# Layer 1 of a graph network: GpSimd's gather program written out for 49 blocks, with indices read from the edge table

**Profiler page.** How to read it: one execution, slowest core, us unless ns; L and a number is a source line. 1 busy time by engine, 2 the same in 40 slices (tenths; PEclk the granted TensorE clock), 3 DMA queues, 4 the chain that set the end, 5 groups by cost and what they waited for, 6 DMA issues and landing times. The chain is left out here.

```text
span 1969.7 us, 37823 instructions
## 1 busy us (share of the span) xinstructions
PE 1468.9 (75%) x10165; PEld 1095.6 (56%) x10165; DVE 1014.3 (51%) x3262; ACT 947.9 (48%) x2310; POOL 1047.0 (53%) x1151
## 2 busy tenths in 40 slices
PE   0166659999999999999999993485665656656555
PEld 0155537777777777777777773243343433434434
DVE  4899935555555555555555554155344343343344
ACT  0299947676676766766667661021111111111144
POOL 0388844454454444544544434666666666666600
PEclk9999999999999999999999997687777777777766
DMA  1277643544544445445455443232222222222169
GB/s 34 72 167 167 143 113 90 131 121 116 130 108 124 131 105 130 121 115 131 108 124 133 104 117 74 36 67 54 54 47 53 48 53 53 47 53 53 26 199 324
DMA packets 435913, 200.77 MB, mean 102 GB/s; under 512 B 382585, under 2 KB 408710, under 8 KB 435866
## 3 DMA queue, kind: packets, MB, share of 16 engines
q1 hardware_dynamic: 343384, 142.00, 27.6%
q0 software_dynamic: 28224, 32.57, 9.6%
q10 hardware_dynamic: 64258, 25.65, 4.8%
HBM read 131.49 MB, written 55.79 MB: 95 GB/s over the span
## 5 line engine op out<-in xcount | busy, mean ns | idle before, releaser
L827 POOL DMA_INDIRECT fast_gathered<-h_table,fast_gather_i x441 | 439.8, 997 | 486.1 <-PE bank L969 320.3
L1186 POOL DMA_INDIRECT fast_gathered<-h_neighbours_table,fast_index_i x441 | 425.9, 966 | 197.7 <-issue 186.1
L1086 ACT ACTIVATE fast_h<-bank,b_s 128x384 f32<-128x384 f32 (+1 forms) x490 | 299.1, 622 | 177.1 <-PE bank L996 133.8
L1247 PE MATMUL node_sums<-twice,fast_self_rows 128*64 128x128 f32 x784 | 134.8, 412 | 257.4 <-DMA fast_gathered<-h_neighbours_table,fast_index_i 252.9
L1278 ACT ACTIVATE fast_z_in<-node_sums 128x512 f32<-128x512 f32 x49 | 29.3, 597 | 528.2 <-PE node_sums L1253 331.2
L1247 PEld LDWEIGHTS node_sums<-twice,fast_self_rows 128*64 128x64 f32 x784 | 116.6, 215 | 297.0 <-issue 297.0
L1093 ACT ACTIVATE fast_h<-fast_h 128x384 f32<-128x384 f32 (+1 forms) x490 | 263.7, 558 | 0.0
L1005 PE MATMUL bank<-fast_h,w_s 128*128 128x384 f32 (+1 forms) x490 | 236.1, 564 | 3.2 <-issue 2.0
L1253 PE MATMUL node_sums<-fast_hot,fast_gathered 128*64 128x256 f32 (+1 forms) x980 | 217.0, 437 | 19.4 <-issue 19.3
L1232 DVE BATCH_NORM_STATS2 z_stats<-z_t (+1 forms) x48 | 33.3, 694 | 376.2 <-ACT z_t L1289 247.0
L859 DVE TENSOR_TENSOR fast_message<-bank,b_s 128x192 f32<-128x192 f32 x147 | 52.5, 357 | 316.9 <-PE bank L1025 217.5
(11 more groups left out here) (237 smaller groups left out, 2519.5 us busy)
## 6 DMA issues: line engine op xcount, KB each, us to landing
fast_local<-local_rows SPq DMA_DIRECT2D x49, 576.0 KB
h_neighbours_table<-fast_h_rows SPq DMA_DIRECT2D x49, 320.0 KB
fast_self_rows<-h_neighbours_table SPq DMA_DIRECT2D x49, 320.0 KB
h_table<-prep_normed ACTq DMA_DIRECT2D x49, 256.0 KB, 2.7
fast_own_rows<-h_table SPq DMA_DIRECT2D x49, 256.0 KB
fast_own_cols<-h_cols SPq DMA_DIRECT2D x49, 256.0 KB
x_plus_h<-fast_total SPq DMA_DIRECT2D x49, 256.0 KB
finish_resid<-x_plus_h SPq DMA_DIRECT2D x49, 256.0 KB
```

The lines of the kernel that those rows point to most:

```text
L827: pool.indirect_dma_start(gathered[slot][:, j * D:(j + 1) * D], None, h0_t, bass.IndirectOffsetOnAxis(ap=gather_i[q][:, n:n + 1], axis=0))\
L1086: A(to[at][:, 0:w], psum[:, 0:w], ACT.Exp, bias=b_s[:, :]).then_inc(done, 1)
L1186: pool.indirect_dma_start(gathered[q][:, c * MW:(c + 1) * MW], None, h1_t, bass.IndirectOffsetOnAxis(ap=index_i[q][:, c:c + 1], axis=0))\
L1247: nc.tensor.matmul(banks[6 + q % 2][h * D:(h + 1) * D, k * P:(k + 1) * P], self_rows[q][:, at:at + D], twice[:, :], start=(k == 0), stop=F ...
```

**Old kernel.**

| what | us |
|---|---|
| time, median of 3 runs (1935.30 to 1936.89) | 1936.12 |
| span of the profiled execution | 1969.7 |
| first start of a layer 1 gather, from the start of the span | 1203.4 |
| last start of a layer 1 gather | 1862.9 |
| busy in the span: PE / DVE / ACT / POOL | 1468.9 / 1014.3 / 947.9 / 1047.0 |
| layer 1 gathers, busy (441 of 966 ns) | 425.9 |

**Computes.**

```python
h = relu(layernorm(x))
neigh = segment_sum(h[src], dst, num_segments=n)   # gather rows by edge, sum by target node
z = h + neigh
z = relu(z @ W1 + b1) @ W2 + b2
z = relu((z - mean(z, 0)) * rsqrt(var(z, 0) + 1e-5) * gamma + beta)
x = x + h + z
```

**Patch.** GpSimd's program of the stage no longer uses `rounds`. A Python loop writes all 49 blocks out, each gather has a constant address and takes its 128 indices from the column of `far_src` itself. The four small index buffers, the copies into them and the semaphore `index_ready` go, as does GpSimd's own wait on `gather_done`. The programs of the other engines are as before.

```diff
--- before.py
+++ after.py
@@ -1136,8 +1136,6 @@
                         act.preload_act_table_set(EXP_LN_SET)
                         rounds(act, unit_stages(order, LAG), BLOCKS, 2)
 
-        COPIED = 3
-
         def edges1():
 
             cuts = []
@@ -1150,7 +1148,6 @@
 
                 s = phase_semaphores(ph, "fast1")
 
-                index_i = t("index_i", [128, CT], RING, I32)
                 gathered = t("gathered", [128, CT * MW], RING)
                 hot = t("hot", [128, CT * HW])
                 self_rows = t("self_rows", [128, SUBS * MW], RING)
@@ -1158,9 +1155,9 @@
                 marks_twice = t("marks_twice", [128, SUBS * 2 * SLOTS])
                 equal, equal_pair = t("equal", [128, CT * SLOTS], 1)[0], t("equal_pair", [128, SUBS * SLOTS], shifts + 1)
                 gather_done, self_loaded = ([s(f"{n}_{i}") for i in range(RING)] for n in ("gather_done", "self_loaded"))
-                (index_ready, hot_ready, nodes_summed, z_in_ready, pre_done, hid_ready, post_done,
+                (hot_ready, nodes_summed, z_in_ready, pre_done, hid_ready, post_done,
                  z_ready, stats_done, matched, doubled, paired) = (s(n) for n in (
-                     "index_ready", "hot_ready", "nodes_summed", "z_in_ready", "pre_done",
+                     "hot_ready", "nodes_summed", "z_in_ready", "pre_done",
                      "hid_ready", "post_done", "z_ready", "stats_done", "matched", "doubled", "paired"))
                 with nc.Block("edges1") as block:
                     @block.sync
@@ -1174,20 +1171,17 @@
 
                     @block.gpsimd
                     def _(pool):
-                        def gather(b, q, turn):
-                            wait_from(pool, gather_done[q], 16 * CT * turn, passed_pool)
-                            wait_from(pool, nodes_summed, b - RING + 1, passed_pool)
-                            wait_from(pool, matched, b - RING + 1, passed_pool)
-                            for n in range(CT // COPIED):
-                                nc.gpsimd.tensor_copy(index_i[q][:, n * COPIED:(n + 1) * COPIED],
-                                                      far_src[:, bass.ds(b * CT + n * COPIED, COPIED)]).then_inc(index_ready, 1)
-                                hold(pool, index_ready, CT // COPIED * b + n + 1, passed_pool)
-                                for c in range(n * COPIED, (n + 1) * COPIED):
-                                    pool.indirect_dma_start(
-                                        gathered[q][:, c * MW:(c + 1) * MW], None, h1_t,
-                                        bass.IndirectOffsetOnAxis(ap=index_i[q][:, c:c + 1], axis=0))\
-                                        .then_inc(gather_done[q], 16)
-                        rounds(pool, [(0, gather)], BLOCKS)
+                        for b in range(BLOCKS):
+                            q = b % RING
+                            if b >= RING:
+                                pool.wait_ge(nodes_summed, b - RING + 1)
+                                pool.wait_ge(matched, b - RING + 1)
+                            for c in range(CT):
+                                tile = b * CT + c
+                                pool.indirect_dma_start(
+                                    gathered[q][:, c * MW:(c + 1) * MW], None, h1_t,
+                                    bass.IndirectOffsetOnAxis(ap=far_src[:, tile:tile + 1], axis=0))\
+                                    .then_inc(gather_done[q], 16)
 
                     @block.vector
                     def _(dve):
```

**Forecast.** GpSimd's gathers were taken to bound layer 1: 551 us of gathers plus 6 + 5 us of allowances bring the stage from 660 to about 562 us, a gain of 98, everything else staying; forecast 1838 us, range 1824 to 1862.

**After the run.** New time over old: 0.9498, so faster.

The changed kernel takes 1839.66 us (median of 4 runs, 1837.56 to 1840.79) against 1935.71 us before (4 runs, 1935.17 to 1936.89): the ratio is 0.9498, 95% interval 0.9485 to 0.9512, a gain of 96 us.

The account below looks back on a forecast made before the run.

Parts of the forecast that it names:

- GpSimd sets the pace, and TensorE and VectorE can follow: Layer 1: GpSimd's gathers set the pace, 13.5 us a block; TensorE needs 8.1, so it and VectorE could follow faster gathers.
- A gather every 1.25 us is left: GpSimd in layer 1, after the change: 441 gathers 1.25 us apart, 551 us in all, 11.25 us a block.
- Two late stops for the longer straight code, and 0.1 us a block for the waits that stay, 11 us: GpSimd's written-out stage: 6 us for two stops where code arrives late, plus 5 us for remaining waits.
- The stage takes 660 us before: Layer 1 before the change: 441 gathers start between 1203.4 and 1862.9 us, 659.5 us, one per 1.499 us.
- Copies, waits and the loop's bookkeeping go together for up to 109 us: GpSimd in layer 1: removing 147 copies, their 147 waits and the loop's own bookkeeping gives at most 109 us.
- The way to end slower, gathers that take 0.27 us longer when their indices come from the wide table: Gathers reading the wide edge table's columns: 0.27 us longer each, 119 us in all, time 1946 us; a small chance.

**Why the prediction was right, and which steps of it missed.**

The main cause: GpSimd's own instructions set the pace of layer 1, and each of the 147 index copies held it up, 0.21 us by the copy and the wait for it and, for the 120 copies in the loop, 0.54 us more by a counting semaphore increment behind that wait. (The helper for waits adds this increment where the awaited value is no constant, so only in the loop.) That gives 147 x 0.21 + 120 x 0.54 = 31 + 65 = 96 us, and the measured gain is 1935.71 - 1839.66 = 96.05 us.

- **GpSimd sets the pace, and TensorE and VectorE can follow: right.** TensorE went from 60 to 67 us busy in 100 us and still waited for gathered rows. With one gather in nine left out of the changed kernel and TensorE's and VectorE's work kept, the time fell from 1839.66 to 1772.19 us.
- **A gather every 1.25 us is left: right.** The starts are 1.259 us apart. The trace shows no idle beyond 0.31 us between two gathers of the stage.
- **Two late stops for the longer straight code, and 0.1 us a block for the waits that stay, 11 us: missed, too large.** The written-out stage takes 554.1 us, 4 us above 440 spacings of 1.25 us, and holds no stop. The price was read from a stop of 2.92 us on entering the loop, which belonged to that one execution: a second profile of the kernel before has no such stop. No row stood behind the 0.1 us a block; in the changed kernel no wait at the head of a block adds to the idle of 0.31 us. The instruction queue moved 30 packets and 0.25 MB, against 28 and 0.23 before. The Trainium skill, "Runtime: NRT & Kernel Launch", section "Instruction fetch mechanics", says that the sequencer fetches ahead in sequence and that crossing a block of code is mostly hidden; this trace agrees, with no idle over 0.31 us in 554 us of straight code.
- **The stage takes 660 us before: missed by 8 us.** The profile was of a long execution; a second one of the same kernel has 651.8 us from the first gather to the last. The difference is two stops of the first, the one of 2.92 us and one of 4.91 us ahead of it, in written-out code, which the prediction did not take out of its base; what made them is not shown. This error and the allowance above, each about 8 us, cancel: the forecast was a gain of 98 us in the stage, measured are 97.7. That the forecast time of 1838 us lies so close to the measured 1839.66 us is in part luck.
- **Copies, waits and the loop's bookkeeping go together for up to 109 us: the size was right (97.7 us in the stage), but the loop's turn has next to no part in it.** With the loop kept and one copy of nine indices in place of three of three, the kernel took 1870.37 us, 67 of the 96 us. With all blocks written out, constant addresses and the three copies put back it took 1870.41 us. Adding only the increment to that brought it to 1949.72 us. Copies at constant addresses inside the loop left it at 1936.8 us, so the register address costs nothing that shows. Counting 0.75 us for a copy in the loop and 0.21 us outside it, the stage before would be 554.1 + 120 x 0.75 + 27 x 0.21 = 649.8 us; the second profile has 651.8. The 2 us left are about the size of four idles of 0.94 us in it, 0.63 us above the usual each and 2.5 us together, and these stand at the same gathers in the written-out kernel with the increment, so they are not the loop's. With one copy a block in the loop, where they are absent, the stage is 585.6 us and the same prices give 554.1 + 40 x 0.75 + 9 x 0.21 = 586.0: nothing that shows is left for the loop's turn.
- **The way to end slower, gathers that take 0.27 us longer when their indices come from the wide table: did not come.** No row stood behind the 0.27 us, and the median gather is 944 ns, 947 ns before.

What stays open is why an increment costs 0.54 us behind a copy and nothing that shows at the head of a block. In the loop three further waits with their increments stand there, and still the copy that follows them starts at most 0.02 us after the end of the gather ahead of them (second profile). They follow a gather of 0.94 us, whereas those behind the copies follow an instruction of 0.19 us; that they are hidden under the gather is only argued. Open as well is what makes the four idles of 0.94 us. They come one every 90 gathers wherever three copies a block carry the increment, in the loop or written out; without the increment, and with one copy a block, they are absent.

**What to carry to other kernels.**

When the engine that sets a stage's pace is an issuing one, read its timeline instruction by instruction and price the gaps, not the busy time: the copies were busy for 29 us, and with their waits and increments they cost 96. Look at what follows a wait as well as at the wait: here a bookkeeping increment cost 0.54 us a time on the critical engine, and writing the program out removed it only because constant waits carry none. Take a second profile where span and time of the first disagree (1969.7 against 1936.12 us here), before its longest gaps are used as prices.

**What the runs showed of the hardware that was not expected.**

- A semaphore increment issued by GpSimd between a wait and the next gather costs 0.54 us where the wait is for a copy of 0.19 us (idle of 0.81 us in place of 0.27 us, 147 times in a written-out kernel that differs by the increment alone).
- A GpSimd copy of 128x9 integers takes 203 ns (median of 49), one of 128x3 192 ns (median of 147), so merging three copies saves nearly two of them.
- A gather's bar of 0.94 us is not its transfer: the rows landed 2.4 us after the issue (median). The Trainium skill, "Perfetto Trace Analysis", section "DMA Instruction — SWDGE (GPSIMD)", says that the profiler ends such an instruction when its descriptors are written and not when the data has moved; this trace agrees.
- TensorE's mean granted clock rose as its gaps closed: 0.76 of full speed in mid-stage before, with TensorE busy 60% of 100 us, 0.80 at 67% after, 0.84 at 72% with eight gathers a block. These are means over stretches at its two levels, 1.2 and 2.4 GHz.
